# One chunk in eleven of a graph layer's source rows pulled by TensorE from SBUF instead of gathered by GpSimd

### What is the reference?

```python
def _rgcn_layer(x, W, self_w, b, src, dst, edge_type, num_nodes):
    xW = jnp.einsum('ni,rio->rno', x, W)
    msg = xW[edge_type, src]
    agg = jax.ops.segment_sum(msg, dst, num_segments=num_nodes)
    return agg + x @ self_w + b
...
h = jax.nn.relu(_rgcn_layer(x, W1, self_w1, b1, src, dst, edge_type, N_NODES))
out = _rgcn_layer(h, W2, self_w2, b2, src, dst, edge_type, N_NODES)
...
x = x + gnn(layernorm(x))
x = x + ffn(layernorm(x))      # one expert pair for all nodes, gelu, layer norm
```

### What does the change do?

In each layer the chunks 11, 22, ..., 319 (29 of 333) aren't gathered. Some 8 to 11 steps ahead of such a chunk TensorE spreads its 128 source numbers over all partitions (one small matmul into the pattern's bank), VectorE compares them with the node numbers in 5 steps of 4 tiles (one-hots `hots`), and TensorE multiplies these with the table's rows in SBUF, 20 matmuls of 512 columns into a bank `pull`. ScalarE copies the bank to the ring's buffer. To free the bank, `plin` is one bank instead of two, so a tile's products start only when the tile before has been read; the copy of the normalized rows in the second layer goes through the bank `phi`. The source numbers are loaded and converted at the start.

```diff
+PERIOD = 11
+PEC = list(range(11, NCH - 12, PERIOD))
+NPE = len(PEC)
+SRCAT = [OB * ((c - 7) // OB) - 1 for c in PEC]
+HOTB = 4
+HOTN = NT // HOTB
+HOTS = 8
+HOTAT = [[c + 1 + j for j in range(HOTN)] for c in SRCAT]
+PULLAT = [[c + 2 + j for j in range(HOTN)] for c in SRCAT]
+PUTAT = [c - 1 for c in PEC]
...
-        plin = [ctx.enter_context(nc.psum_tensor(f"plin{i}", [P, 512], F32)) for i in range(2)]
+        plin = ctx.enter_context(nc.psum_tensor("plin", [P, 512], F32))
+        pull = ctx.enter_context(nc.psum_tensor("pull", [P, 512], F32))
...
                     for c in range(NCH):
+                        if c in PEC:
+                            continue
                         g = L * NCH + c
...
                 if t < NT - 2:
-                    eng.activation(plin[t % 2][0:m, D:2 * D], xfr[0:m, t, :], ACT.Copy).then_inc(xf_copy, 1)
+                    take_phi(xh_lo, t + 1)
+                    eng.activation(phi[0:m, 0:D], xfr[0:m, t, :], ACT.Copy).then_inc(phi_full, 1)
...
+            def put_rows(L, i):
+                g = L * NCH + PEC[i]
+                eng.wait_ge(hot_used, HOTN * (L * NPE + i + 1))
+                if g >= GR:
+                    eng.wait_ge(chunk_mm, g - GR + 1)
+                eng.activation(gath[g % GR], pull[:, :], ACT.Copy).then_inc(rows_put, 1)
...
+            def spread_src(L, i):
+                n = L * NPE + i
+                if n > 0:
+                    eng.wait_ge(hot_ready, HOTN * n)
+                eng.wait_ge(onehot_ready, L * NBAT + min(SRCAT[i] // OB + NOB, NBAT))
+                eng.matmul(psrc, ident16[0:NPE, i:i + 1].to_broadcast([NPE, P]), srcrow[0:NPE, :],
+                           start=True, stop=True).then_inc(src_full, 1)
+
+            def pull_rows(L, i, j):
+                rows = ln_rows if L == 0 else h_rows
+                n = HOTN * (L * NPE + i) + j
+                eng.wait_ge(hot_ready, n + 1)
+                if j == 0 and n > 0:
+                    eng.wait_ge(rows_put, L * NPE + i)
+                for b in range(HOTB * j, HOTB * (j + 1)):
+                    m = rows_of(b)
+                    ins = eng.matmul(pull[:, :], hots[0:m, n % HOTS, b % HOTB, :], rows[0:m, b, :], start=(b == 0),
+                                     stop=(b == NT - 1))
+                ins.then_inc(hot_used, 1)
...
-                            if 2 <= T < NT + 2:
-                                eng.wait_ge(h_lo, T - 1)
-                            elif T >= NT + 2:
-                                eng.wait_ge(tail, TAIL_N * (t - 2) + 1)
-                                eng.wait_ge(xh_lo, t - 1)
+                            if 1 <= T <= NT:
+                                eng.wait_ge(h_lo, T)
+                            elif T > NT:
+                                eng.wait_ge(tail, TAIL_N * (t - 1) + 1)
...
-                            eng.wait_ge(gathered[s], 16 * (g // GR + 1))
+                            if c in PEC:
+                                eng.wait_ge(rows_put, L * NPE + PEC.index(c) + 1)
+                            else:
+                                eng.wait_ge(gathered[s], fetched(g))
...
+            def one_hot_rows(L, i, j):
+                n = HOTN * (L * NPE + i) + j
+                if n >= HOTS:
+                    eng.wait_ge(hot_used, n - HOTS + 1)
+                if j == 0:
+                    eng.wait_ge(src_full, L * NPE + i + 1)
+                eng.tensor_tensor(hots[:, n % HOTS, :, :],
+                                  psrc.rearrange("p (a e) -> p a e", a=1).to_broadcast([P, HOTB, EC]),
+                                  nodes[:, HOTB * j:HOTB * (j + 1)].rearrange("p (b a) -> p b a", a=1).to_broadcast(
+                                      [P, HOTB, EC]), ALU.is_equal).then_inc(hot_ready, 1)
...
+                        for i in range(NPE):
+                            if c in HOTAT[i]:
+                                one_hot_rows(L, i, at(HOTAT[i], c))
```

More of the change, by code:

```diff
@@ L49 @@
 NOB = 3
+NBAT = -(-NCH // OB)
 GC = 16
@@ L96, with fast_use, fetched @@
 CONV2 = [SPLITAT[3 + i // 3] + 6 + 3 * (i % 3) for i in range(CONV)]
-PTR_SELF = [(SELFAT[_t], "self", _t) for _t in range(NT)]
-PTR_BOTH = sorted(PTR_SELF + [(XFAT[_t], "xf", _t) for _t in range(NT)])
+PERIOD = 11
[8 more added lines that the diff above has]
+PUTAT = [c - 1 for c in PEC]
+SHIFT = 1250.0
+PTR_USES = [sorted([(SELFAT[_t], "self", _t) for _t in range(NT)] + (
+    [(XFAT[_t], "xf", _t) for _t in range(NT)] if _L else [])) for _L in range(2)]
 def at(table, c):
     return table.index(c) if c in table else None
[L105 to L110, removed]
+def fast_use(L, step, kind, i):
+    return L * len(PTR_USES[0]) + PTR_USES[L].index((step, kind, i))
 def fast_earlier(use):
-    earlier = [kind for _, kind, _ in PTR_BOTH[:max(use - NT, 0)]]
-    return min(use, NT) + earlier.count("self"), earlier.count("xf")
+    earlier = [kind for _, kind, _ in (PTR_USES[0] + PTR_USES[1])[:use]]
+    return earlier.count("self"), earlier.count("xf")
+def fetched(g):
+    return 16 * sum(1 for k in range(g % GR, g + 1, GR) if k % NCH not in PEC)
 def general_self_use(L, t):
@@ L162, in program @@
         base_row = sb("base_row", [1, ROWS * P], I32)
-        gb = sb("gb", [1, 2, D])
+        nodes = sb("nodes", [P, NT])
+        srcrow = sb("srcrow", [P, EC], F16)
+        hots = sb("hots", [P, HOTS, HOTB, EC], F16)
         gb16 = sb("gb16", [1, 2, 2, D], F16)
@@ L169, in program @@
         colsum = sb("colsum", [P, KT, 2, NT])
+        gb = selfT[0:1, :, :, :].rearrange("p a k n -> p (a k n)").bitcast(F32).rearrange("p (l d) -> p l d", l=2)
+        src_i = xh[:, 0, 0:2 * EC].bitcast(I32)
+        nodes_i = xh[:, 1, 0:2 * NT].bitcast(I32)
         gath = [ring[:, i * 2 * D:(i + 1) * 2 * D] for i in range(GR)]
@@ L186, in program @@
         pattern = ppat[:, 0:SC]
+        psrc = ppat[:, P:P + EC]
         pbase = phi
         banks4 = [*pchunk, ppat]
-        ybank = [*plin, ptr, phi]
+        ybank = [plin, pull, ptr, phi]
         edges_in = [sem(f"edges_in{a}") for a in range(3)]
@@ L237, in program @@
         tail = sem("tail")
-        xf_copy = sem("xf_copy")
+        src_in = sem("src_in")
+        src_ready = sem("src_ready")
+        src_full = sem("src_full")
+        hot_ready = sem("hot_ready")
+        hot_used = sem("hot_used")
+        rows_put = sem("rows_put")
         xh_hi = sem("xh_hi")
@@ L398, in _ @@
                     load_x(eng, 3)
+            first = (PEC[0] - PERIOD + 1) * EC
+            eng.dma_start(src_i[0:NPE, :], src[first:first + PERIOD * EC * NPE].rearrange(
+                "(i e) -> i e", e=PERIOD * EC)[:, (PERIOD - 1) * EC:PERIOD * EC]).then_inc(src_in, 16)
             for L in range(2):
@@ L477, in _ @@
             eng.iota(chunk_i[:, :], pattern=[[P, ROWS]], base=0, channel_multiplier=1).then_inc(consts, 1)
+            eng.iota(nodes_i[:, :], pattern=[[P, NT]], base=-int(SHIFT), channel_multiplier=1).then_inc(consts, 1)
             eng.wait_ge(consts, 1)
@@ L618, in relu_rows @@
                 m = rows_of(t)
-                acc = plin[t % 2]
+                acc = plin
                 eng.wait_ge(lin_done, t + 1)
@@ L648, in _ @@
                     for c in range(STEPS):
+                        if c in PUTAT:
+                            put_rows(L, at(PUTAT, c))
                         if L == 0 and c in CONV1:
@@ L654, in _ @@
                             t = at(SELFAT, c)
-                            keep_self(L, t, fast_self_use(L, t))
+                            keep_self(L, t, fast_use(L, c, "self", t))
                         if c in SPLITAT:
@@ L672, in _ @@
                             t = at(XFAT, c)
-                            keep_xfT(t, fast_xf_use(t))
+                            keep_xfT(t, fast_use(1, c, "xf", t))
             with eng.Else():
@@ L729, in _ @@
         def _(eng):
-            eng.wait_ge(consts, 4)
+            eng.wait_ge(consts, 5)
             eng.wait_ge(rows_ready, 1)
@@ L738, in _ @@
             for j in range(ROWS):
-                ins = eng.transpose(plin[0][0:1, j * P:(j + 1) * P], emin[:, j:j + 1], ident[:, :])
+                ins = eng.transpose(plin[0:1, j * P:(j + 1) * P], emin[:, j:j + 1], ident[:, :])
             ins.then_inc(rows_turned, 1)
@@ L743, in _ @@
             eng.wait_ge(edges_ready, 1)
+            eng.wait_ge(src_ready, 2)
             bad = eng.value_load(order_bad, min_val=0, max_val=1)
@@ L765, in products @@
                 b = T % 2
-                acc = plin[b][0:m, 0:D]
+                acc = plin[0:m, 0:D]
                 for k in range(k0, k1):
@@ L812, in _ @@
                             s = g % GR
-                            hot = onehot[:, (L * (-(-NCH // OB)) + c // OB) % NOB, c % OB, :]
-                            eng.wait_ge(gathered[s], 16 * (g // GR + 1))
-                            eng.wait_ge(onehot_ready, L * (-(-NCH // OB)) + c // OB + 1)
+                            hot = onehot[:, (L * NBAT + c // OB) % NOB, c % OB, :]
```

(37 more changed lines are left out.)

### What did one profiled run look like?

How to read it: one execution, slowest core, us unless ns; L and a number is a source line. 1 busy time by engine, 2 the same in 40 slices (tenths; PEclk the granted TensorE clock), 3 DMA queues, 4 the chain that set the end, 5 groups by cost and what they waited for, 6 DMA issues and landing times.

```text
span 1052.3 us, 17595 instructions
## 1 busy us (share of the span) xinstructions
PE 684.7 (65%) x5881; PEld 487.0 (46%) x5881; DVE 623.3 (59%) x1668; ACT 400.3 (38%) x709; POOL 720.0 (68%) x769
## 2 busy tenths in 40 slices
PE   0137666776667666773666776667666776759995
PEld 0025544554445444552444554445544554526675
DVE  6656465654455555542466665666666666549896
ACT  5344245533333333322234443344334432355540
POOL 4477777777777777745777777777777777128670
PEclk9998876687667877786576678667776687769998
DMA  4654334333433333322333333333333333120001
GB/s 127 220 170 133 111 110 115 111 111 111 116 111 110 111 114 110 109 74 74 106 105 104 105 106 105 106 106 106 106 106 105 106 106 106 28 93 1 21 26 53
DMA packets 51564, 106.65 MB, mean 101 GB/s; under 512 B 11981, under 2 KB 30156, under 8 KB 51468
## 3 DMA queue, kind: packets, MB, share of 16 engines
q0 software_dynamic: 31968, 87.34, 29.0%
q1 hardware_dynamic: 17972, 16.60, 4.9%
q10 hardware_dynamic: 1528, 1.51, 0.4%
HBM read 97.72 MB, written 7.68 MB: 100 GB/s over the span
## 4 chain that ended last, share of the span: by engine, by line
POOL 33%; PE 28%; DMA 19%; issue 13%; DVE 5%; SPq 1%; ACT 0%; DVEq 0%; POOLq 0%
POOL ring L514 33%; PE plin L791 10%; DMA ring<-lnx,idx 10%; DMA ring<-h,idx 7%; PE pchunk L820 5%; PE plin L784 3%; PE pchunk L886 3%; PE plin L903 2%; PE plin L779 1%; PE phi L903 1%; PE ptr L903 1%; PE ppat L886 1%; DMA xs<-in_x 1%; DMA ring<-in_L_ffn_b 1%; DVE ln_cols L949 1%
## 5 line engine op out<-in xcount | busy, mean ns | idle before, releaser
L820 PE MATMUL pchunk<-onehot,ring 128*128 128x96 f16 x2664 | 280.4, 242 | 302.2 <-DMA ring<-lnx,idx 151.5
L1115 DVE TENSOR_TENSOR agg<-agg,pchunk 128x192 f32 x666 | 235.1, 353 | 303.3 <-PE pchunk L820 273.6
L514 POOL DMA_INDIRECT ring<-h,idx x333 | 317.2, 953 | 121.0 <-issue 89.0
L514 POOL DMA_INDIRECT ring<-lnx,idx x333 | 317.4, 953 | 109.4 <-issue 81.7
L820 PEld LDWEIGHTS pchunk<-onehot,ring 128*128 128x128 f16 x2664 | 188.3, 115 | 406.8 <-DMA ring<-lnx,idx 198.1
L791 PE MATMUL plin<-W,stage 128*128 128x256 f16 (+1 forms) x1920 | 296.8, 300 | 0.0
L791 PEld LDWEIGHTS plin<-W,stage 128*128 128x128 f16 (+1 forms) x1920 | 194.9, 109 | 30.9
L1045 DVE TENSOR_TENSOR stage<-phi,stage 128x512 f16<-128x512 f32 x152 | 104.7, 689 | 60.2 <-ACT phi L605 58.6
L605 ACT ACTIVATE phi<-agg 128x512 f32<-128x512 f32 x152 | 90.0, 592 | 97.7 <-DVE stage L1045 97.7
L600 ACT ACTIVATE stage<-agg 128x1024 f16<-128x1024 f32 (+1 forms) x80 | 82.2, 1030 | 41.1 <-DVE agg L1115 41.1
L593 ACT ACTIVATE selfT<-ptr 128x512 f16<-128x512 f32 (+1 forms) x40 | 23.4, 586 | 192.5 <-PE ptr L759 192.5
(11 more groups left out here) (159 smaller groups left out, 572.4 us busy)
## 6 DMA issues: line engine op xcount, KB each, us to landing
ring<-lnx,idx POOLq DMA_INDIRECT x333, 2.8
ring<-h,idx POOLq DMA_INDIRECT x333, 2.8
turned<-in_L_gnn_W SPq DMA_DIRECT2D x2, 2048.0 KB, 10.2
h<-h_rows SPq DMA_DIRECT2D x19, 128.0 KB
out_rows<-ring SPq DMA_DIRECT2D x19, 128.0 KB, 2.5
lnx<-ln_rows SPq DMA_DIRECT2D x2, 1024.0 KB
xs<-in_x ACTq DMA_DIRECT2D x2, 512.0 KB, 5.1
xs<-in_x SPq DMA_DIRECT2D x2, 512.0 KB, 9.1
```

The source lines that it names most:

```text
L514: eng.indirect_dma_start(out=gath[g % GR], out_offset=None, in_=table[L][:, :], in_offset=bass.IndirectOffsetOnAxis(ap=idx[:, c:c + 1], ax ...
L820: ins = eng.matmul(pchunk[g % SR][:, h * SC:(h + 1) * SC], gath[s][:, part * D + h * P:part * D + (h + 1) * P], hot, start=(part == 0), st ...
L1115: eng.tensor_tensor(to, to, pchunk[g % SR][:, 0:KT * SC].rearrange("p (h r n) -> p h r n", h=KT, r=R), ALU.add).then_inc(chunk_add, 1)
```

### What were the times without the change?

| | us |
|---|---|
| median of 3 runs (lowest, highest) | 1055.09 (1054.22, 1055.29) |
| the profiled execution, time | 1054.14 |
| its span | 1052.3 |
| PE busy | 684.7 (65%) |
| VectorE (DVE) busy | 623.3 (59%) |
| ScalarE (ACT) busy | 400.3 (38%) |
| GpSimd (POOL) busy | 720.0 (68%) |

### Faster or slower?

Change in run time: +13.6%.

The changed kernel takes 1197.63 us (median of 4 runs, 1195.28 to 1201.58) against 1055.19 us before in the same measurement: ratio 1.1356, 95% interval 1.1318 to 1.1393. It is 142 us slower. The profiled execution took 1195.41 us, its span is 1193.6 us.

What follows compares the result with a forecast made beforehand. GpSimd's issue of gathers was taken to bound the kernel, with a floor of 982 us. A judged gain of 41 us, less some 3 us for the single bank, gave 1017 us, with 8 chances in 10 for 988 to 1054.

Steps and rivals of the forecast that it cites:

- GpSimd's pace bounds the layers: In both layers, GpSimd's gather issue sets 1.254 us per chunk; 29 fewer gathers per layer save at most 73 us, floor 982.
- A pull costs TensorE 4.6 us: On TensorE, 20 matmuls per pull at 228 ns; with 6.8 us of other matmuls, 11.4 of 12.5 us at full clock.
- VectorE has 10.5 and 12.2 us of work in 12.5 us: On VectorE, five compares add 3.4 us per eleven chunks to 7.0 us in the first layer and 8.7 in the second.
- Working in order, with the pulls waiting for compares: VectorE works in order, one step behind TensorE; eleven chunks take 12.9 us in the first layer, 13.3 in the second.
- The single bank costs some 3 us: At each layer's end the single bank delays the last tile's products; some 3 us allowed, with no row pricing it.
- The strongest way to a slower kernel: TensorE's clock stays at 0.74, eleven chunks take 15.2 instead of 13.8 us, kernel about 1135 us; slower by over 0.2%: 0.13.

### Why was the prediction wrong?

The prediction was 1017 us, in a range of 988 to 1054; the kernel takes 1197.6 us.

**The main cause.** The kernel takes 1197.6 us instead of 1055.2. The change makes TensorE wait, in its own program order, at two places for each chunk that it pulls (sums up from the table in SBUF): for VectorE's compares, each one step ahead of its part of the pull, and for ScalarE's copy of the pulled rows, one step ahead of the chunk. VectorE and ScalarE stand for some 5 to 6 us at a time in the split of a finished tile, four pieces handed through one PSUM bank. Before, TensorE could go three chunks ahead of VectorE meanwhile, as there are three banks for chunk sums; now the pull blocks it, and all chunks behind the pull. With the pulls multiplying by a ready one-hot, so that they wait for no compare, and all work kept, the kernel took 1107.5 us; with the chunk's wait for the copy gone as well, 1063.8 us. The two waits are 134 of the 142 us. Leaving all work in place and only putting the pulls three steps behind their compares instead of one, and the pulled chunk later, gave 1108.4 us and cut the wait for compares from 126 to 9 us; the wait for the copies stayed at 56 us, as in ScalarE's order the copy still stood one step ahead of its chunk.

Point by point:

- *GpSimd's pace bounds the layers, 1.254 us for a chunk, and skipping 29 gathers per layer is worth up to 73 us.* Right as a bound. With both waits taken out the first layer's gathers took 390.5 us against 417.7 in the kernel before; with 15 of the 20 matmuls of each pull left out as well they took 381.2 us, which is 304 x 1.254.
- *A pull costs TensorE 4.6 us, the full clock will be granted, and 11.4 of 12.5 us are used.* Nearly right. In the changed kernel TensorE was busy 360.5 us in the 468 us of the first layer, 360.5 x 11/333 = 11.9 us for eleven chunks, and under the 304 x 1.254 = 381 us that GpSimd would need there; the granted clock rose from 0.77 to 0.88 over the layer. A pull took 169.3/29 = 5.8 us, since part of it ran at the lower of the clock's two levels. In the timeline one group of four 512-column matmuls took 1.68 us up to the next group, after an idle time of 5.33 us and at a granted clock of 0.50 (354 to 360 us), and 0.86 us after steady work at 1.00 (366 to 372 us). That is 420 and 215 ns a matmul. The Trainium skill gives the isolated gap of matmuls in "TensorE: Matmul & The Clock Gate", section "Back-to-back issue gap", as columns divided by 1.2 GHz, or by 2.4 GHz and 2.5 ns more; worked out from it, 427 and 216 ns is the estimate for 512 columns. The trace agrees with both levels. The page's line of the first layer's pulls in the changed kernel:

```profile
L809 PE MATMUL pull<-ln_rows,hots 128*128 128x512 f16 x580 | 169.3, 419 | 59.4 <-DVE hots L1160 57.8
```

- *VectorE has 10.5 and 12.2 us of work in 12.5 us.* A little high: it was busy 295.6 us in the first layer and 328.1 us in the second, 295.6 x 11/333 = 9.8 and 328.1 x 11/333 = 10.8 us for eleven chunks; a compare took 682 ns. VectorE wasn't full in the changed kernel: in the first layer it waited 128 us for TensorE's chunk sums.
- *Working in order, with the pulls waiting for compares, stretches eleven chunks to 12.9 and 13.3 us, "as a judgement".* This is the step that failed. Measured: 464.0/333 x 11 = 15.3 us and 488.9/333 x 11 = 16.1 us. The prediction named the coupling, "one step behind TensorE", and put 0.4 and 0.8 us over GpSimd's 12.5 us on it; it came to 2.8 and 3.6 us. No row stood behind the size that it gave. Rows for it were there: the split's pieces took 689 ns on VectorE and waited for ScalarE's 592 ns copies, four pieces per tile, so that VectorE is away an estimated 4 x (0.689 + 0.592) = 5.1 us for almost every one of a layer's 20 tiles; and a pull occupies five of every eleven steps. A wait of one step on such an engine had to be priced at several us whenever the two meet. TensorE waited 126 us for compares in all, 126/58 = 2.2 us for each pulled chunk, and 56/58 = 1.0 us for the copies, which the prediction didn't price at all. ScalarE's side of the split in the kernel before:

```profile
L605 ACT ACTIVATE phi<-agg 128x512 f32<-128x512 f32 x152 | 90.0, 592 | 97.7 <-DVE stage L1045 97.7
```

- *The single bank costs some 3 us.* Right: with the bank and no pulls the kernel took 1056.7 us, ratio 1.0024 to before.
- *The strongest way to a slower kernel is a clock that stays at 0.74, 1135 us.* The wrong mechanism. The clock rose, and the kernel was slower still. The way that came true, waits on other engines inside TensorE's order, was among the prediction's own sentences but not taken as a way to the other side.

The Trainium skill says in "PSUM — Partial Sum Buffer", section "Engine vs sequencer instructions", that the queues of ScalarE, VectorE and GpSimd are strictly first in, first out, and that matmuls start and complete in program order. This trace agrees: the 0.58 us copy of pulled rows started at 204.07 us, behind a whole split, although the last pull's matmuls had started at 196.54 us, and the chunk waited 5.99 us for it.

**What stays beyond the waits.** Without them the kernel took 1063.8 us, still 82 us over the 982 us that GpSimd's pace allows (1055 less 58 skipped gathers of 1.254 us). Making only 5 of the 20 matmuls of each pull then gave 1014.2 us, leaving the compares out gave 1009.5 us. So the added loads on TensorE and VectorE matter together, mostly in the second layer, whose gathers took 432.6 us without both waits, where GpSimd's pace needs 381. These were single runs, and how much the tile splits add there was not taken apart. Nor was an order that hides the copies as well as the compares tried with all work in place: in the kernel with the pulls three steps behind, one copy started at 369.97 us, behind a split, for a last pull that had started at 360.50 us. Whether a copy placed ahead of the split gives back the 44 us between 1107.5 and 1063.8 stays open.

### What carries over to other kernels?

When work moves from a saturated engine to idle ones, the sum of busy times tells only whether it can fit. Look next at where each new wait stands in the order of the engine that feeds the critical path, and at the longest stretch for which the engine waited for stands in something else: the distance in the order has to cover that stretch, here some 5 to 6 us, and not the 0.6 us of the instruction itself. The distance counts in the order of both engines: handing the rows over earlier didn't bring the copy forward, as its own place on ScalarE was left where it was. An experiment that keeps all work and feeds the waiting instruction ready-made data tells such a wait from load.

### What did the runs show of the hardware?

Idle time on TensorE also made its work longer. In the first layer of the changed kernel TensorE was busy 360.5 us at a mean granted clock of 0.88; with both waits gone it was busy 334.8 us at 0.96 with about the same matmuls (2947 and 2974 records in the two stretches). Busy time multiplied by the mean clock, a rough estimate, is 317 and 321 us, so the clock accounts for the 26 us. After an idle time of 5.33 us that ended at 356.67 us the granted clock was 0.50 (354 to 360 us), the lower of its two levels, 1.2 of 2.4 GHz.

GpSimd's gathers kept their median of 953 ns while VectorE's busy share in the second layer went from 60% (253.1 of 420 us) to 75% (324.7 of 435 us, without both waits); no slowing of the gathers shows in it.
